# A reordered opening of a fused attention kernel, with 22 matmuls of zeros on TensorE in it

## What was changed

The opening is reordered. The norm vectors come as one row and are spread over the partitions by a matmul with ones and a copy on ScalarE. The norm weight is no longer multiplied into the query and value weights on GpSimd but comes in with the scale when M and W2 are split. The tokens of image 0 are normalised and split in three spans (128, 384 and 512 columns), the low parts all on VectorE, the high parts on ScalarE from the input directly. TensorE gets 3, 5, 6 and 8 matmuls of zeros (512 columns, f16) at four places. In the slots, the t pieces of image 0 and the first of image 1 go to the two output banks, and the group statistics, the normalisation and the high parts of the next image come one slot earlier. At the end, the last output tile is computed in two halves of 256 columns, each stored on its own. Left out of the diff below are declarations of tiles and semaphores.

```diff
@@ -37,9 +37,9 @@
 
     T_AT = {1: (0, 0, 1), 2: (0, 1, 1), 5: (1, 0, 0), 6: (1, 1, 0)}
     STATS_AT = {0: 0, 1: 1}
-    GROUP_AT = 2
-    NORMALISE_AT = 3
-    HIGH_AT = {3: 0, 4: 1}
+    GROUP_AT = 1
+    NORMALISE_AT = 2
+    HIGH_AT = {2: 0, 3: 1}
...
     will_make("v", 0, 0)
-    will_make("t", 0, 0, 0, bank=False)
-    will_make("t", 0, 1, 0, bank=False)
+    for m in range(CK):
+        will_make("t", 0, m, 0, bank=False)
     for g in range(SLOTS):
         b, i = divmod(g, QT)
         if i in T_AT and b + T_AT[i][0] < B:
-            will_make("t", b + T_AT[i][0], T_AT[i][1], T_AT[i][2])
+            will_make("t", b + T_AT[i][0], T_AT[i][1], T_AT[i][2], bank=(b > 0))
         if g + 1 < SLOTS:
             will_make("v", *divmod(g + 1, QT))
     use_no = {what: n for n, what in enumerate(uses)}
...
@@ -218,13 +222,22 @@
 
         D_PLACE = ps_s[0][:, M_AT + C:M_AT + CK * (C + 1):C + 1]
         T_COL = M_AT + CK * (C + 1)
-        w2_place = ps_s[1][:, 0:CK * C].rearrange("p (k c) -> p k c", k=CK)
+        w2_place = ps_s[1][:, :].rearrange("p (k c) -> p k c", k=CK)[:, :, 0:C]
 
         def t_place(b, m, h):
 
             if (b, h) == (0, 0):
                 return slice(P, HALF), ps_o[m][:, 0:HALF - P]
+            if b == 0 or (b, h) == (1, 0):
+                return slice(h * HALF, (h + 1) * HALF), ps_o[m][:, :]
             return slice(h * HALF, (h + 1) * HALF), bank_of("t", b, m, h)[:, :]
+
+        SPANS = (slice(0, P), slice(P, HALF), slice(HALF, N))
+
+
+
+        LAST_PARTS = [(c, 0, HALF) for c in range(CK)] + [(c, HALF, N) for c in range(CK - 1)]
+        LAST_PARTS += [(CK - 1, HALF, HALF + HALF // 2), (CK - 1, HALF + HALF // 2, N)]
 
         def part_at(g):
 
@@ -270,17 +283,19 @@
                     transpose(g - 1)
                 if i == LOAD_AT and b + XRING - 2 < B:
                     load(b + XRING - 2)
-                H, k = divmod(g - LAG - 4, 4)
-                if k == 0 and 0 <= H < HALVES - 1 and H % 2 == 1:
-                    sp.wait_ge(res_ready, CK * (H + 1))
-                    sp.dma_start(out_v[H // 2], ximg[:, (H // 2) % XRING, :, :]).then_inc(stored[(H // 2) % XRING], 16)
+                for of in ((g,) if g < SLOTS - 1 else (g - 1, g) if g == SLOTS else ()):
+                    H, k = divmod(of - LAG - 4, 4)
+                    if k == 0 and 0 <= H < HALVES - 1 and H % 2 == 1:
+                        sp.wait_ge(res_ready, CK * (H + 1))
+                        sp.dma_start(out_v[H // 2], ximg[:, (H // 2) % XRING, :, :]).then_inc(stored[(H // 2) % XRING], 16)
+
 
             r = (B - 1) % XRING
-            for c in range(CK):
-                sp.wait_ge(res_ready, CK * (HALVES - 1) + c + 1)
-                sp.dma_start(out_v[B - 1][:, c, :], ximg[:, r, c, :]).then_inc(stored[r], 16)
+            for n, (c, lo, hi) in enumerate(LAST_PARTS):
+                sp.wait_ge(res_ready, CK * (HALVES - 2) + n + 1)
+                sp.dma_start(out_v[B - 1][:, c, lo:hi], ximg[:, r, c, lo:hi]).then_inc(stored[r], 16)
             for q in range(XRING):
-                sp.wait_ge(stored[q], 16 * (B // XRING) + (16 * (CK - 1) if q == r else 0))
+                sp.wait_ge(stored[q], 16 * (B // XRING) + (16 * (len(LAST_PARTS) - 1) if q == r else 0))
 
         @block.gpsimd
         def _(pool):
@@ -309,30 +324,15 @@
             pool.wait_ge(ones_ready, 1)
             G.affine_select(ident[:, :], ones[:, :], [[-1, P]], ALU.is_equal, 0.0, base=0,
                             channel_multiplier=1).then_inc(ident_ready, 1)
-            pool.wait_ge(wqk_loaded, 16)
-            pool.wait_ge(norm_loaded, 16)
-            nw_all = nwb[:, 0, :].unsqueeze(1).broadcast_to([P, CK, C])
-            G.tensor_tensor(wqs[:, :, :], wqk[:, 0:CK, :], nw_all, ALU.mult).then_inc(wqs_ready, 1)
             pool.wait_ge(consts, 1)
             inverse_deviation(0)
 
-
-            at = slice(HALF, N)
-            pool.wait_ge(rstd_ready, 1)
-            for c in range(CK):
-                G.tensor_scalar(norm32[:, c, at], ximg[:, 0, c, at], wide_t[:, 0, 2 * c:2 * c + 1], rstd[:, c:c + 1],
-                                ALU.subtract, ALU.mult).then_inc(norm0[c][1], 1)
-            pool.wait_ge(wv_loaded, 16)
-            G.tensor_tensor(wvs[:, :, :], wv[:, :, :], nw_all, ALU.mult).then_inc(wvs_ready, 1)
-            c = CK - 1
-            pool.wait_ge(nhi0[c][1], 1)
-            G.tensor_tensor(n_lo[:, 0, c, at], norm32[:, c, at], n_hi[:, 0, c, at], ALU.subtract).then_inc(nlo0[c][1], 1)
-
-            add_bias(0)
             for b in range(1, B):
                 inverse_deviation(b)
                 for h in range(2):
                     split_low(b, h)
+                if b == 1:
+                    add_bias(0)
                 add_bias(b)
 
...
-            def split_high0(c, h):
-                act.wait_ge(norm0[c][h], 1)
-                at = slice(h * HALF, (h + 1) * HALF)
-                nc.scalar.activation(n_hi[:, 0, c, at], norm32[:, c, at], ACT.Copy).then_inc(nhi0[c][h], 1)
+            def split_high0(s):
+
+                act.wait_ge(nbias_ready, 1)
+                for c in range(CK):
+                    last = nc.scalar.activation(n_hi[:, 0, c, SPANS[s]], ximg[:, 0, c, SPANS[s]], ACT.Identity,
+                                                bias=nbias[:, c:c + 1], scale=rstd[:, c:c + 1])
+                last.then_inc(nhi0[s], 1)
...
+            nc.scalar.dma_start(norm_row[:, :], norm_wb.rearrange("(a c) -> a c", a=1)).then_inc(norm_loaded, 16)
             nc.scalar.dma_start(cols[:, :], small).then_inc(small_loaded, 16)
-            nc.scalar.dma_start(nwb[:, :, :].rearrange("p s c -> p (s c)"),
-                                norm_wb.rearrange("(a c) -> a c", a=1).broadcast_to([P, 2 * C])).then_inc(norm_loaded, 16)
             act.wait_ge(ones_ready, 1)
             nc.scalar.activation(table[:, :], ones[:, 0:1], ACT.Exp)
-            for c in range(CK):
-                split_high0(c, 0)
+            act.wait_ge(norm_spread, 1)
+            nc.scalar.activation(nwb[:, :, :].rearrange("p s c -> p (s c)"), ps_x[1][:, 0:2 * C], ACT.Copy).then_inc(nwb_ready, 1)
+            split_high0(0)
             act.wait_ge(factor_ready, 1)
             for k in range(CK):
-                nc.scalar.activation(m_hi[:, k, :], m_place(k), ACT.Copy, scale=factor[:, 0:1]).then_inc(mhi_ready, 1)
-            for c in reversed(range(CK)):
-                split_high0(c, 1)
+                nc.scalar.activation(m_hi[:, k, :], m_place(k), ACT.Copy, scale=fcols[:, 0, k:k + 1]).then_inc(mhi_ready, 1)
+            split_high0(1)
             act.wait_ge(piece_done, pieces["first",] + 1)
             act.wait_ge(tbias_ready, 1)
             for m in range(CK):
                 last = nc.scalar.activation(t_hi[:, 0, m, 0:P], bank_of("first")[:, m * P:(m + 1) * P], ACT.Identity,
                                             bias=tbias[:, m:m + 1])
             last.then_inc(piece_hi, 1)
+            split_high0(2)
             act.wait_ge(factor_ready, 2)
-            nc.scalar.activation(w2_hi[:, :, 0:C], w2_place, ACT.Copy, scale=factor[:, 1:2]).then_inc(w2hi_ready, 1)
+            for k in range(CK):
+                nc.scalar.activation(w2_hi[:, k, 0:C], w2_place[:, k, :], ACT.Copy,
+                                     scale=fcols[:, 1, k:k + 1]).then_inc(w2hi_ready, 1)
 
             for g in range(SLOTS + 1):
                 b, i = divmod(g, QT)
@@ -512,8 +517,15 @@
                 at = slice(h * HALF, (h + 1) * HALF)
                 dve.wait_ge(values_done, CK * H + c + 1)
                 dve.wait_ge(xb_ready, CK * (b + 1))
-                V.scalar_tensor_tensor(out=ximg[:, b % XRING, c, at], in0=ps_o[c][:, :], scalar=unscale[:, 1:2],
-                                       in1=ximg[:, b % XRING, c, at], op0=ALU.mult, op1=ALU.add).then_inc(res_ready, 1)
+                if (H, c) != (HALVES - 1, CK - 1):
+                    V.scalar_tensor_tensor(out=ximg[:, b % XRING, c, at], in0=ps_o[c][:, :], scalar=unscale[:, 1:2],
+                                           in1=ximg[:, b % XRING, c, at], op0=ALU.mult, op1=ALU.add).then_inc(res_ready, 1)
+                    return
+                for part, bank in enumerate((ps_o[c], ps_s[0])):
+                    dve.wait_ge(values_done, CK * H + c + 1 + part)
+                    _, lo, hi = LAST_PARTS[part - 2]
+                    V.scalar_tensor_tensor(out=ximg[:, b % XRING, c, lo:hi], in0=bank[:, 0:hi - lo], scalar=unscale[:, 1:2],
+                                           in1=ximg[:, b % XRING, c, lo:hi], op0=ALU.mult, op1=ALU.add).then_inc(res_ready, 1)
 
             def fold_bias(t, w):
 
@@ -522,11 +534,12 @@
                 steps[0] += 1
 
             V.memset(ones[:, :], 1.0).then_inc(ones_ready, 1)
+            V.memset(n_lo[:, 1, 0, 0:HALF], 0.0).then_inc(zeros_ready, 1)
             step(V.memset(chan[:, :], 0.0))
             dve.wait_ge(small_loaded, 16)
```

(190 more changed lines are left out.)

## The computation

```python
# x: (32, 256, 32, 32) f32; GROUPS = 8, EPS = 1e-5; all weights f32
h = _group_norm(x, norm_w, norm_b)
qkv = jnp.einsum('bchw,oc->bohw', h, qkv_w) + qkv_b[None, :, None, None]
q, k, v = jnp.split(qkv, 3, axis=1)
N = H * W
q = q.reshape(B, C, N).transpose(0, 2, 1)
k = k.reshape(B, C, N)
v = v.reshape(B, C, N).transpose(0, 2, 1)
scale = C ** (-0.5)
attn = jax.nn.softmax(jnp.einsum('bqc,bck->bqk', q, k) * scale, axis=-1)
h = jnp.einsum('bqk,bkc->bqc', attn, v)
h = h.transpose(0, 2, 1).reshape(B, C, H, W)
h = jnp.einsum('bchw,oc->bohw', h, proj_w) + proj_b[None, :, None, None]
return x + h
```

## Baseline

| | |
|---|---|
| time, median of three runs | 1707.46 us |
| the profiled execution's own time | 1707.2 us |
| its span | 1705.4 us |
| TensorE busy | 1674.9 us (98%) |
| VectorE busy | 1280.0 us (75%) |
| ScalarE busy | 858.2 us (50%) |
| GpSimd busy | 266.9 us (16%) |
| mean granted TensorE clock | 0.996 |

### Its profile

The page is one execution under the profiler, slowest core; times in us unless marked ns, Lnnn a source line. Parts: engine busy times, 40 slices in busy tenths (PEclk is TensorE's granted clock), DMA queues, the critical chain, the costliest instruction groups (busy, mean ns, idle before and its releaser), DMA issues.

```text
span 1705.4 us, 23219 instructions
## 1 busy us (share of the span) xinstructions
PE 1674.9 (98%) x8500; PEld 835.7 (49%) x8500; DVE 1280.0 (75%) x2800; ACT 858.2 (50%) x1225; POOL 266.9 (16%) x169
## 2 busy tenths in 40 slices
PE   5899999999999999999999999999999999999998
PEld 3344544544454444445455454445445444544544
DVE  6877777777777777777777777777777777777764
ACT  2555545555455554455554455554555554555542
POOL 2211011111011111011110111110111101111100
PEclk8999999999999999999999999999999999999999
DMA  2555565555565555555565655556555665555444
GB/s 90 114 106 133 129 128 118 123 106 131 128 136 104 109 129 130 130 127 113 101 136 124 136 108 119 117 126 135 128 109 105 130 130 130 113 124 110 104 107 112
DMA packets 559072, 204.19 MB, mean 120 GB/s; under 512 B 541936, under 2 KB 541936, under 8 KB 558960
## 3 DMA queue, kind: packets, MB, share of 16 engines
q1 hardware_dynamic: 558672, 202.45, 55.5%
q10 hardware_dynamic: 288, 0.27, 0.1%
HBM read 34.87 MB, written 33.55 MB: 40 GB/s over the span
## 4 chain that ended last, share of the span: by engine, by line
PE 96%; DVE 2%; DMA 1%; ACT 1%; POOL 0%; issue 0%; SPq 0%; DVEq 0%; ACTq 0%; POOLq 0%
PE ps_s L668 38%; PE ps_x L668 19%; PE ps_o L725 13%; PE ps_o L727 13%; PE ps_o L726 13%; DVE negmax L478 0%; DMA nwb<-in_norm_wb 0%; DMA pt_lo<-p_lo 0%; POOL norm L323 0%; PE ps_s L760 0%; DVE prob L520 0%; ACT prob L362 0%; DVE t_lo L461 0%; DVE p_lo L507 0%; DVE stats L430 0%
## 5 line engine op out<-in xcount | busy, mean ns | idle before, releaser
L370 ACT ACTIVATE p_hi<-prob,inverse 128x1024 f16<-128x1024 f32 x256 | 293.8, 1148 | 371.0 <-DVE inverse L502 371.0
L362 ACT ACTIVATE prob<-ps_s,shift,unscale 128x1024 f32<-128x1024 f32 x256 | 308.5, 1205 | 276.6 <-DVE shift L491 276.6
L478 DVE TENSOR_REDUCE negmax<-ps_s 128x1 f32<-128x1024 f32 x256 | 312.9, 1222 | 134.9 <-PE ps_s L668 133.7
L668 PE MATMUL ps_s<-n_hi,t_hi 128*128 128x512 f16 x1024 | 388.4, 379 | 2.3 <-ACT prob L362 0.9
L725 PE MATMUL ps_o<-pt_hi,v_hi 128*128 128x512 f16 x1024 | 388.1, 379 | 1.2 <-DMA pt_lo<-p_lo 1.2
L668 PE MATMUL ps_s<-n_lo,t_hi 128*128 128x512 f16 x1024 | 388.1, 379 | 0.0
L668 PE MATMUL ps_s<-n_hi,t_lo 128*128 128x512 f16 x1024 | 388.1, 379 | 0.0
L726 PE MATMUL ps_o<-pt_lo,v_hi 128*128 128x512 f16 x1024 | 388.1, 379 | 0.0
L727 PE MATMUL ps_o<-pt_hi,v_lo 128*128 128x512 f16 x1024 | 388.1, 379 | 0.0
L507 DVE SCALAR_TENSOR_TENSOR p_lo<-prob,inverse,p_hi 128x1024 f16<-128x1024 f32 x256 | 327.8, 1281 | 1.2 <-ACT p_hi L370 1.2
L291 POOL TENSOR_TENSOR rstd<-var,mhalf 128x2 f32<-128x2 f32 x32 | 22.2, 695 | 1039.6 <-DVE var L449 1039.6
(11 more groups left out here) (98 smaller groups left out, 1728.7 us busy)
## 6 DMA issues: line engine op xcount, KB each, us to landing
ximg<-in_x SPq DMA_DIRECT2D x31, 1024.0 KB, 5.5
out<-ximg SPq DMA_DIRECT2D x31, 1024.0 KB, 4.7
pt_hi<-p_hi SPq DMA_TRANSPOSE x256, 3.0
pt_lo<-p_lo SPq DMA_TRANSPOSE x256, 3.1
ximg<-in_x SPq DMA_DIRECT2D x2, 512.0 KB, 7.0
out<-ximg SPq DMA_DIRECT2D x2, 512.0 KB, 2.6
wqk<-in_qkv_w SPq DMA_DIRECT2D x1, 512.0 KB, 4.2
nwb<-in_norm_wb ACTq DMA_DIRECT2D x1, 256.0 KB, 6.0
```

Source lines behind the costliest of these rows:

```text
L362: nc.scalar.activation(prob[:, j, :], ps_s[g % 2][:, :], ACT.Exp, bias=shift[:, j:j + 1], scale=unscale[:, 0:1], accum_out=rowsum[:, j:j + ...
L370: nc.scalar.activation(p_hi[:, j, :], prob[:, j, :], ACT.Copy, scale=inverse[:, j:j + 1]).then_inc(phi_ready, 1)
L478: V.tensor_reduce(negmax[:, g % GT:g % GT + 1], ps_s[g % 2][:, :], AX.X, ALU.max, negate=True).then_inc(max_ready, 1)
L668: last = T.matmul(dst, lhs(k), rhs(k), start=(n == 1), stop=(n == 3 * chunks))
```

## Expected

TensorE, without idle time from slot 7 on, was taken to bound the kernel's middle; opening 2.5, first slots 2.0 and end 0.9 summed to 5.4 us gained, giving 1702.0 us, range 1698.8 to 1705.2.

## On the chip

New time over old: 0.9978, so close to no change.

The changed kernel takes 1703.74 us (median of 11 runs, 1700.62 to 1704.56) against 1707.14 us for the kernel before (median of 11, 1706.7 to 1709.0): ratio 0.9978, 95% interval 0.9970 to 0.9986. That is 3.4 us less; 5.4 us had been forecast. The profiled execution took 1703.9 us, its span is 1702.2 us against 1705.4, and TensorE is busy for 1686.5 us against 1674.9, the zeros included.

What follows compares the result with a forecast made beforehand.

Steps and rivals of the forecast that it cites:

- That the zeros hold the clock up: Opening: if the zeros hold TensorE's clock up, M's 3.77 us and W2's 3.78 us would run in about half.
- The opening: Up to the first piece of v: GpSimd leaves the chain, VectorE sets the pace; v at about 28.2, 2.5 us gained.
- The first slots: TensorE's idle around 56 to 62 us: earlier image 1 tokens and other banks for t give back about 2 us.
- The end: Last VectorE operation from 0.75 us to about 0.42, last store with a quarter of the bytes: 0.9 us together.
- No loss in the middle: From slot 7 on TensorE has no idle time, so the middle of the kernel can't get shorter.
- a slower kernel at 1712 us: Zeros queue at half speed ahead of first t, and statistics in slot 1 make TensorE wait every image; slower: chance 0.04.

## Afterwards

### Why the prediction was right in its direction and 2 us off in size

**Main cause of the outcome.** The change gains about 5.7 us of span in three stretches and loses 2.5 again in one. The gains, from the traces: 1.5 us in the opening (the first piece of v at 29.27 us instead of 30.75), 2.0 in the first slots (from the scores of slot 1 to the first values part), 2.25 at the end. The loss: the first v piece and the two t pieces of slot 0 run at 1.2 instead of 2.4 GHz. TensorE idles from 25.8 to 29.27 us while VectorE and ScalarE scale and split W2; in that gap the granted clock falls to 0.50 and stays there to about 35, and the way from the v piece to slot 1's scores takes 6.62 us instead of 4.11. With 15 further matmuls of zeros in the gap, and nothing else altered, it takes 4.11 again, the span falls from 1702.2 to 1699.9 us and the time to 1701.63 (1700.97 to 1701.67; the changed kernel 1703.17 to 1704.56 and once 1700.62). With the next image's work put back one slot, and the same opening, the clock happened not to fall in the profiled execution: there too it took 4.11 us, and the span was 1698.7.

**That the zeros hold the clock up.** The prediction let the products of M and W2 run in about half their time if they did, and then took full speed for granted in all that follows. Half of the first held: W2's product took 1.97 us instead of 3.78, M's 3.76 as before, behind eight matmuls of zeros. (In three other executions with the same instructions up to there M's took 2.47, 3.01 and 3.24 us.) The second, the clock behind the zeros, is the step that failed. The change's zeros end at 17.54 us; after them TensorE has three gaps, of 1.2, 1.4 and 3.5 us, and the clock was at 0.50 from 21.5 to 24.9 and again from 28.3 to 35.2. With zeros in all three gaps it stayed at 1.00 until slot 1's scores had begun.

The Trainium skill's page "TensorE: Matmul & The Clock Gate", Part 1, says that the slow clock is the default state which activity lifts and idling brings back, and that the moment at which it is lifted differs from run to run. By that page the gaps were a risk. The traces agree that the clock falls in gaps and that executions differ: the gap of 3.5 us ahead of slot 0's v piece dropped it in one execution (0.50 over 29 to 34 us) and not in another with the same instructions (1.00).

**The opening: the first v piece at about 28.2 us, 2.5 us gained.** The prediction took GpSimd out of the chain and let VectorE set the pace. The v piece came at 29.27, 1.5 gained. The steps before it were sized well: M's largest entry 2.8 us earlier (2.5 forecast), slot 0's scores 7.2 us earlier (28.15 to 20.95; "some 7" forecast). The missing 1.1 us is the clock again, in two places. About 0.4 us lies ahead of the first t product (18.69 us; 18.25 in three other executions): M's product at 3.76 us pushed W2's product and six zeros back in TensorE's in-order queue, so that the matmul that spreads M's largest entry, whose operand VectorE had ready at about 14.0 us, ran only at 15.43; there TensorE set the pace. Most of the rest is slot 0's second six score matmuls, which stood 0.43 us apart instead of 0.22. With zeros in all gaps the v piece starts at 28.20, and with the next image's work put back one slot, where the second fall did not come and the first was over at 23.5 us instead of 24.9, at 28.43. So the size was near what the opening takes when the clock is up. That it was earned by the order alone is not shown: without any zeros the v piece came at 31.94 us, later than the 30.75 before, and no run separates the parts of the reordering.

**The first slots: about 2 us,** from earlier tokens of image 1 and other banks for t. From the scores of slot 1 to the first values part it took 35.03 us instead of 37.01, 1.98 less. The size was right, one of its two reasons was not: with the next image's statistics, normalisation and high parts put back one slot, the stretch takes 35.06. The earlier tokens give nothing. That leaves the banks of t together with the output bias, which now comes later. TensorE's waits for low parts in the shared banks (1.16, 2.26 and 1.65 us before) are gone in that kernel, which speaks for the banks; no run has them alone, so it stays open.

**The end: 0.9 us,** for a last VectorE operation and a last store on fewer columns. It gave 2.25. The smaller last operation and store were sized nearly right: 0.75 to 0.48 us and 3.1 to 2.3 us, 1.1 us in the kernel before with that part alone. What the prediction left out, as it had TensorE idle nowhere from slot 7 on, is the store of image 30, which the change issues behind the last two transposes: with that alone the kernel before lost its 1.2 us wait for the last transpose and took 1.35 us less from the first values part to the end. The diff showed the moved store, and the waits of TensorE the 1.2 us; they were not put together.

**No loss in the middle.** Crowding VectorE's work for the next image into earlier slots made TensorE wait nowhere: it is busy for 1490.0 of the 1490.0 us from 110 to 1600 us in both kernels. The forecast of a slower kernel at 1712 us rested on such waits and on the zeros standing in the way at half speed. The six ahead of the spreading matmul did stand in the way for a part of the 0.4 us above, but taking the zeros out changed nothing for the better: 0.9979 of the time before, against 0.9978 with them.

**The sum.** Forecast 2.5 + 2.0 + 0.9 = 5.4 us; measured 1.5 + 2.0 + 2.25 - 2.5 = 3.2 of span and 3.4 of time. Two misses of opposite sign, the clock (-3.6 together) and the transposes' wait (+1.35), are why the time, 1703.74 us, still lies near the 1702.0 forecast; that they offset each other in part is luck.

**What stays open** is what the 22 zeros of the change are worth. One pair of traces says 1.8 us (1704.0 without, 1702.2 with), the ratios of the times say nothing that exceeds their intervals.

### What to carry to other kernels

A chain that passes through TensorE has to be priced with the clock of the moment at which each matmul runs, so list TensorE's gaps in the new order, not only the work in it; filler belongs into the last gap ahead of the work on the chain: here 15 zeros there gave 2.3 us on top of the 22 elsewhere, whose own worth stayed open. A transposing DMA that TensorE waits for should not stand behind a large store in the same queue near the end, where no later work hides the wait. When a kernel is bound by one engine for most of its length, cut the span at a few fixed moments (first dependent piece, first full slot, end) and compare the stretches: here that separated effects of 1 to 2.5 us in 1700.

### What the runs showed of the hardware that was not expected

- The clock fell not only in the 3.5 us gap. In the changed kernel it was at 0.50 from 21.5 us on, after gaps of only 1.2 us (17.5 to 18.7) and 1.4 us (19.5 to 20.95) around 0.8 us of work.
- The same instructions met different clocks in different executions, and that goes with much of the spread: 1700.62 to 1704.56 us over 11 runs of the changed kernel, 1700.87 to 1705.83 over 9 without zeros, but only 1700.97 to 1701.67 over 5 with the decisive gap filled. The kernel before shows it too: in the company of the experiments its executions with a mean clock of 0.999 or 1.0 took 1706.5 to 1707.6 us, and those at 0.996 or 0.997 took 1707.4 to 1708.9 but for one of 1706.6. Without zeros the mean clock does not sort the runs (1700.87 us at 0.997, 1705.78 at 0.998).
- In the first microseconds the granted clock is given as 1.00 although M's product, at 7.31 us, took 3.76 us, as long as W2's in the kernel before (3.78 us), which ran at a granted 0.50. Without zeros it is given as 1.00 up to 32 us, while slot 0's score matmuls stand 0.43 us apart, the distance they have at 0.50. Durations of like matmuls are the better witness there.
- Issuing a transpose from SyncE's queue took 2.0 to 2.2 us behind a 1024 KB store, near the end and in the middle of the kernel, and 1.2 to 1.3 us without it.
